# The top-16 attention layer run as one stream of 32 units instead of two batches of 16

## The edit

The units of both batches are numbered 0 to 31 and run through every engine as one stream, four units ahead of the step that consumes them, across the border of the batches. What stood between the batches is put between units. Batch 1's turn goes to steps 3 and 4 of batch 0 and its projection to steps 6 and 7, with the stores to DRAM behind them and the loads at steps 8 and 12; batch 0's output product and its addition to x go to steps 5 and 7 of batch 1, and the statistics of the next layer norm to step 8. The tokens of that norm are normalized after the last unit. The transposed weights move to a buffer of four in the upper half of `area` (seven before). The zeroing of rows of qs is done once, for batch 0. The last unit of batch 0 is no longer weighted by VectorE but by GpSimd as the others; unit 31 still is by VectorE. The 18 matmuls ahead of batch 1's projection (line 640) are left out.

The diff, cut to its core (renamed semaphore keys and unit numbers are left out):

```diff
@@ schedule
+    if ("post", "t2", 0) in out:
+        i, j = out.index(("post", "t2", 0)), out.index(("attn", "t2", 1))
+        out[i:j + 1] = [("attn", "t2", 1)] + out[i:j]
     return out
+WITHIN = [("turn", ATT["t2"]["ln"], 1), ("proj", "t2", 1), ("post", "t2", 0)]
+TURN_AT, PROJ_AT, POST_AT, STATS_AT = {3: 0, 4: 1}, {6: 0, 7: 1}, {5: 0, 7: 1}, 8
+def top_plan(b):
+    n = 2 * HP
+    units = list(range(B * n))
+    return units[:4] if b == 0 else [], [units[b * n + i + 4:b * n + i + 5] for i in range(n)]
+def unit_key(a, g):
+    return (a, g // (2 * HP), *divmod(g % (2 * HP), 2))
...
+        top_pr = area[:, 4096:8192].rearrange("p (r n) -> p r n", r=4)
+        def weights_at(a, n):
+            return top_pr[:, n % 4, :] if ATT[a]["kind"] == "top" else pr[:, n % RP, :]
@@ tensor
-            def ln(i, b):
-                for c in range(CC):
-                    k = open_slot(pe, ("ln", i, b, c))
+            def ln(i, b, cs=range(CC), slot=None):
+                for c in cs:
+                    k = open_slot(pe, ("ln", i, b, c), slot)
...
-            def proj(a, b):
+            def proj(a, b, ms=range(CC), slot=None):
...
-                        waits = b == 1 or a == "s1"
+                        waits = (b == 1 or a == "s1") and slot is None
...
                     side(ahead[i])
                     if qh and i > 1:
                         values(i - 3)
+                    if kind == "top" and b == 0 and i in TURN_AT:
+                        ln(ATT[a]["ln"], 1, (TURN_AT[i],), "third")
+                    if kind == "top" and b == 0 and i in PROJ_AT:
+                        proj(a, 1, (PROJ_AT[i],), "third")
+                    if kind == "top" and b and i in POST_AT:
+                        post(a, 0, (POST_AT[i],), "third")
                 values(len(steps) - 2)
-            def post(a, b):
+            def post(a, b, gs=range(2), slot=None):
...
             for s in sched:
-                run[s[0]](*s[1:])
+                if s not in WITHIN:
+                    run[s[0]](*s[1:])
@@ scalar
+                    held = 4 if kind == "top" else RP
+                    if n >= held:
+                        act.wait_ge(sem("pv"), (n - held) // 2 + 1)
...
                         top_side(ahead[i])
-                            top_exp(2 * HP - 1)
-                        if i >= 4 and i % 2 == 0:
-                            product_out(i // 2 - 2)
+                            top_exp(B * 2 * HP - 1)
+                        if i % 2 == 0 and (b or i >= 4):
+                            product_out(*divmod(b * HP + i // 2 - 2, HP))
+                        if b == 0 and i in TURN_AT:
+                            ln(ATT[a]["ln"], 1, (TURN_AT[i],))
+                        if b == 0 and i in PROJ_AT:
+                            split_evac("q", a, 1, PROJ_AT[i], L, ATT[a]["qb"])
@@ vector
-                if ("norm", i, b) not in relaxed:
...
+                if ("norm", i, b) not in relaxed and not stats_only:
+                    tokens_normalized(i, b)
+            def tokens_normalized(i, b):
+                prev = ln_calls.index(("ln", i, b)) - 1
+                if prev >= 0:
+                    filled(dve, (*ln_calls[prev], CC - 1))
+                dve.wait_ge(sem("rstd"), at("rstd", i, b))
+                for t in range(TB):
+                    dve.tensor_scalar(xn[:, t, :], x[:, b * TB + t, :], mv[:, t, 0:1], rstd[:, t:t + 1],
+                                      ALU.subtract, ALU.mult).then_inc(sem(xn_sem(i, b)), mark(xn_sem(i, b), i, b, t))
...
                     side(ahead[i])
                     if kind == "top":
+                        if b == 0 and i in TURN_AT:
+                            turn(ATT[a]["ln"], 1, (TURN_AT[i],))
+                        if b == 0 and i in PROJ_AT:
+                            split("q", a, 1, PROJ_AT[i], L)
+                        if b and i in POST_AT:
+                            update(a, 0, POST_AT[i], ATT[a]["gate"])
+                        if b and i == STATS_AT and ("norm", MLP["m2"]["ln"], 0) in sched:
+                            ln(MLP["m2"]["ln"], 0, stats_only=True)
                         continue
...
-                    tmp = onorm[:].rearrange("p (t c) -> p t c", t=4)
+                    tmp = (area[:, 0:1024] if (s, b) == ("t2", 0) else onorm[:]).rearrange("p (t c) -> p t c", t=4)
...
+                    if s == ("norm", MLP["m2"]["ln"], 0):
+                        tokens_normalized(*s[1:])
+                    elif s not in WITHIN:
+                        run[s[0]](*s[1:])
@@ gpsimd
-                for p in range(HP):
-                    units = (0, 1) if p < HP - 1 else (0,)
+                if b:
+                    return
+                pairs = B * HP
+                for q in range(pairs):
+                    units = (2 * q, 2 * q + 1) if q < pairs - 1 else (2 * q,)
...
-                elif s[0] == "proj":
+                elif s[0] == "proj" and s not in WITHIN:
                     proj(*s[1:])
@@ sync
+                    if kind == "top" and b == 0:
+                        if i in PROJ_AT:
+                            stack("q", a, 1, PROJ_AT[i], L)
+                        if i == 8:
+                            stack_in(sp, "q", a, 1, 0, L)
+                        if i == 12:
+                            stack_in(sp, "q", a, 1, 1, L)
```

More of the change, by code:

```diff
@@ L628, in ln @@
                     mm.then_inc(sem(f"full{k}"), 1)
-            def proj(a, b):
+            def proj(a, b, ms=range(CC), slot=None):
                 w, _, _ = att_views(a)
                 pe.wait_ge(sem("sp_" + a), at("sp_" + a, "all"))
-                for t, m in split_order(a):
+                for t, m in [tm for tm in split_order(a) if tm[1] in ms]:
                     lo = (0 if t == "q" else C) + m * P
-                    k = open_slot(pe, (t, a, b, m))
+                    k = open_slot(pe, (t, a, b, m), slot)
                     if (t, m) == ("q", 0):
-                        waits = b == 1 or a == "s1"
+                        waits = (b == 1 or a == "s1") and slot is None
                         for _ in range(18 if waits else 0):
@@ L658, in attn, with first_pass @@
                 nk = S if kind in ("cross", "top") else P
-                def first_pass(p, u):
+                def first_pass(p, u, b=b):
                     m = p // 4
@@ L667, in first_pass @@
                             pe.wait_ge(sem(landed("k", m, par)), at(landed("k", m, par), a, kb))
-                        pe.wait_ge(sem("mzero"), at("mzero", a, b))
+                        if kind != "top" or b == 0:
+                            pe.wait_ge(sem("mzero"), at("mzero", a, b))
                     k = open_slot(pe, ("p1", a, b, p, u), "third")
@@ L698, in side @@
                     for t in tasks:
-                        if t[0] == "t":
+                        if kind == "top":
+                            _, b_, p, u = unit_key(a, t)
+                            first_pass(p, u, b_)
+                        elif t[0] == "t":
                             turn(t[1])
@@ L706, in scores @@
                     if kind == "top":
-                        if (p, qh) == (HP - 1, 1):
+                        if (b, p, qh) == (B - 1, HP - 1, 1):
                             pe.wait_ge(sem("topl"), at("topl", a, b))
@@ L748, in values @@
                     o = sl[2 + 2 * (p % 2)][:, 0:512]
-                    e = [pr[:, step_no[(a, b, i + qh)] % RP, :].rearrange("p (j n) -> p j n", j=2) for qh in range(2)]
+                    e = [weights_at(a, step_no[(a, b, i + qh)]).rearrange("p (j n) -> p j n", j=2) for qh in range(2)]
                     for t4 in range(4) if kind == "win" else (0,):
@@ L760, in values @@
                     mm.then_inc(sem("pv"), mark("pv", a, b, i + 1))
-                start, ahead = side_plan(kind)
+                start, ahead = top_plan(b) if kind == "top" else side_plan(kind)
                 side(start)
@@ L777, in post @@
                     pe.wait_ge(sem(f"pack{g}"), at(f"pack{g}", a, b, HP - 2 + g))
-                for g in range(2):
-                    k = open_slot(pe, ("post", a, b, g))
+                for g in gs:
+                    k = open_slot(pe, ("post", a, b, g), slot)
                     for t in range(4):
@@ L984, in ckv, with ln @@
                     split_evac("k", a, "c", m, B * S, ATT[a]["kb"])
-            def ln(i, b):
+            def ln(i, b, cs=range(CC)):
                 if i in LN_MOD:
@@ L1047, in top_exp @@
-                def top_exp(n):
-                    act.wait_ge(sem("topv"), at("topv", a, b, n // 2, n % 2))
-                    if n == 0 and b == 0:
+                    for g in tasks:
+                        if g >= 3:
+                            act.wait_ge(sem("topw"), at("topw", *unit_key(a, g - 3)))
+                        src = filled(act, ("p1", *unit_key(a, g))).rearrange("p (j n) -> p j n", j=2)[:, :, 0:4 * S]
```

(104 more changed lines are left out.)

## What the kernel has to compute

```python
h = _ln(x) * (1 + sc_mca) + sh_mca
q = (h @ w_q + b_q).reshape(B, L, H, D)              # B=2, L=1024, H=16, D=16
kv = (ctx @ w_kv + b_kv).reshape(B, Lc, 2, H, D)     # Lc=77
scores = jnp.einsum('bqhd,bkhd->bhqk', q, k) / jnp.sqrt(D)
top_s, top_i = jax.lax.top_k(scores, TOPK)           # TOPK=16 of 77
attn = jax.nn.softmax(top_s, axis=-1)
vg = jnp.take_along_axis(v_bh[:, :, None, :, :], top_i[..., None], axis=3)
o = jnp.einsum('bhqk,bhqkd->bqhd', attn, vg).reshape(B, L, C)
x = x + (o @ w_co + b_co) * g_mca
h = _ln(x) * (1 + sc_mlp) + sh_mlp                   # then the gated MLP "m2"
```

## Baseline

| what | before |
|---|---|
| median time | 1837.99 us (1837.97 to 1846.25, 3 runs) |
| the profiled execution's own time, and its span | 1835.9 us, 1834.1 us |
| TensorE busy in the span | 1348.0 us (73%) |
| VectorE busy | 1231.3 us (67%) |
| ScalarE busy | 741.7 us (40%) |
| GpSimd busy | 516.6 us (28%) |
| mean granted TensorE clock | 0.811 of full speed |

### One profiled run, no edit

One profiled execution on the slowest core, in us unless ns is written; L12 is line 12 of the kernel. 1 busy time (PEld: TensorE's weight loads), 2 busy tenths in 40 slices (PEclk: granted clock), 3 DMA queues, 4 the chain that ended last, 5 costly groups with the idle time before them and its releaser, 6 DMA issues. The chain is left out here.

```text
span 1834.1 us, 25778 instructions
## 1 busy us (share of the span) xinstructions
PE 1348.0 (73%) x9181; PEld 711.4 (39%) x9181; DVE 1231.3 (67%) x3100; ACT 741.7 (40%) x1092; POOL 516.6 (28%) x382
## 2 busy tenths in 40 slices
PE   2586957778677787878886764454457997999997
PEld 2432711112311113325564542233234647655565
DVE  8567398884888856675538566995995874434443
ACT  0243125667056673345423232663662222333431
POOL 6344035001030004332306542773672600000000
PEclk9765868999789997658995857557558998799998
DMA  5422601000500003311033523003003200000000
GB/s 176 118 62 52 147 3 55 7 7 10 115 3 7 7 7 83 84 34 32 1 91 76 143 34 76 4 11 68 4 10 125 65 1 12 1 1 12 12 13 12
DMA packets 57857, 81.75 MB, mean 45 GB/s; under 512 B 18557, under 2 KB 29058, under 8 KB 57474
## 3 DMA queue, kind: packets, MB, share of 16 engines
q1 hardware_dynamic: 39826, 49.41, 10.0%
q10 hardware_dynamic: 14352, 19.15, 5.8%
q0 software_dynamic: 3552, 11.54, 2.0%
HBM read 52.05 MB, written 17.25 MB: 38 GB/s over the span
## 5 line engine op out<-in xcount | busy, mean ns | idle before, releaser
L1087 ACT ACTIVATE area<-psum 128x1024 f32<-128x1024 f32 (+1 forms) x352 | 345.7, 1028 | 378.0 <-PE psum L731 317.6
L1373 DVE TENSOR_REDUCE mhalves<-psum 128x2 f16<-128x1024 f32 x256 | 307.1, 1225 | 40.9 <-PE psum L674 35.2
L758 PE MATMUL psum<-area,vs 128*32 128x512 f32 (+1 forms) x1408 | 232.1, 739 | 5.6 <-ACT area L1087 5.5
L731 PE MATMUL psum<-qs,ks 49*128 49x512 f16 (+1 forms) x640 | 140.3, 450 | 68.7 <-DMA qs<-mt 24.2
L1728 POOL TENSOR_SCALAR vare<-mv 128x8 f32<-128x8 f32 x16 | 3.9, 245 | 573.1 <-DVE mv L1326 573.1
L674 PE MATMUL psum<-ks,qs 49*128 49x512 f16 x512 | 109.7, 429 | 72.1 <-ACT area L1087 48.9
L719 PE MATMUL psum<-identf,vs 128*77 128x128 f32 x256 | 63.1, 428 | 120.8 <-POOL vs L1785 120.8
L533 PE MATMUL psum<-ht,wm 128*128 128x512 f16 x576 | 130.6, 388 | 14.3 <-ACT area L1114 8.4
L731 PEld LDWEIGHTS psum<-qs,ks 49*128 49x128 f16 (+1 forms) x640 | 32.1, 104 | 264.5 <-issue 117.0
L1764 POOL MEMSET qs<- 1x4096 uint32 x10 | 35.0, 3503 | 331.1 <-PE psum L731 314.6
L1375 DVE TENSOR_REDUCE m<-psum 128x8 f16<-128x616 f32 (+1 forms) x96 | 88.3, 935 | 48.6 <-PE psum L682 47.8
(11 more groups left out here) (215 smaller groups left out, 2487.8 us busy)
## 6 DMA issues: line engine op xcount, KB each, us to landing
scratch<-area SPq DMA_DIRECT2D x28, 512.0 KB, 5.2
qs<-scratch ACTq DMA_DIRECT2D x90, 128.0 KB, 4.7
ht<-onorm SPq DMA_DIRECT2D x288, 32.0 KB, 2.0
ks<-scratch ACTq DMA_DIRECT2D x36, 128.0 KB, 7.0
qs<-scratch SPq DMA_DIRECT2D x30, 128.0 KB, 3.7
stage<-in_L_xcond_w_m_dram POOLq DMA_DIRECT2D x12, 256.0 KB, 3.3
stage<-in_L_xcond_e_w_dram POOLq DMA_DIRECT2D x12, 256.0 KB, 3.0
wm<-in_L_xcond_w_ada_dram SPq DMA_DIRECT2D x1, 2304.0 KB, 11.2
```

What stands on the lines that cost most here:

```text
L731: mm = pe.matmul(sl[k][0:nk, j * 512:(j + 1) * 512], ks[lo:lo + HALF, 2 * p + j, at_:at_ + nk], qs[lo:lo + HALF, p, qh * 512:(qh + 1) * 51 ...
L758: mm = pe.matmul(o[32 * c:32 * c + 32, :], vs[0:nk, vt, 2 * p + j, :], e[qh][0:nk, j, :], start=(kt == 0), stop=(kind != "self" or kt == T ...
L1087: act.activation(pr[0:nk, n % RP, :], src[0:nk, :], ACT.Exp, scale=SCALE).then_inc(free(("s", a, b, i)), 1)
L1373: dve.tensor_reduce(mhalves[:, p % 2, n, :, t:t + 1], src, AX.X, ALU.max, negate=True).then_inc(free(("p1", a, b, p, u)), 1)
```

## On the chip

Faster: a run takes 1.6% less time than it did.

The changed kernel takes 1809.79 us (median of 6, 1804.47 to 1814.74) where the kernel before takes 1836.88 us (median of 6): 27.1 us less. The ratio on record is 0.984 with a 95% interval of 0.9816 to 0.9865; the two medians alone divide to 0.985. The forecast was 1817 us with a range of 1810 to 1827 us, so the measured median lies just under the range. Direction and cause were forecast, and the gain was larger than the sum had it.

A forecast was written before the change was run, and what follows sets the result against it. VectorE was taken to set the pace inside a batch's units and to stop selecting between batches. Gains 21.9 + 1.6 less 3 us of stalls gave 20.5 us, from 1837.99 to about 1817 us, range 1810 to 1827 us.

The forecast's parts named there:

- hole less moved work: Between the batches: closing VectorE's 35.2 us hole, with its 13.3 us of work moved between units at full cost, returns 21.9 us.
- the term of 3 us (2 to 4 us): In the units: slots held until VectorE reaches them starve it around the second projection half and output products, 2 to 4 us.
- unit 15 weighted by GpSimd saves 1.6 us: End of batch 0: weighting unit 15 on GpSimd takes away VectorE's two 0.80 us passes, 1.6 us.
- normalizing the tokens hides behind the last unit: After the last unit: most of normalizing m2's tokens hides between VectorE's end at 1375.68 and TensorE's take-up at 1380.05 us.
- The way to a slower kernel: In the units: six inserted TensorE tiles each delay scores by a 6.4 us unit, 38 us, about 1853 us; slower 0.02.

## Afterwards

### Why the prediction was right in its cause and too small in its gain

The main cause of the 27.1 us is that VectorE no longer stands idle between the batches. Before, 35.2 us passed between its last work on unit 15 and its first on unit 16: 13.3 us of work that now stands between units, 2.7 us of normalizing m2's tokens, which now stands behind the last unit, and 19.3 us of waits. These waits are the first four lines of VectorE's waits in the units before (1135 to 1376 us; engine and line, what it waited for: us in total, times, longest):

```profile
DVE ht L1340 <- ACT area L1013: 9.7, 2, 8.7
DVE area L1299 <- ACT area L979: 5.7, 2, 4.1
DVE xn L1333 <- POOL rstd L1730: 2.3, 1, 2.3
DVE onorm L1501 <- PE psum L533: 1.6, 2, 1.0
DVE ks L1431 <- ACT vs L1056: 1.5, 2, 0.7
```

Now unit 16 follows unit 15 at once. Two runs show that this is the gain. With the turn and the projection put back between the batches, the output product left in its new place, the hole returned with 41.1 us, 36.1 us of it idle, and the kernel took 1846.45 us against 1809.79 us, 36.7 us more; by its trace about 6 us of that lie in GpSimd's weighting of unit 15, which in that run holds up the turn. With 19.4 us of extra VectorE work inside the units it took 19.3 us longer, so that engine sets the pace there, and 13.3 us of moved work cost their length.

**The step "hole less moved work", 35.2 - 13.3 = 21.9 us, held.** The two traces give 240.7 us for the 32 units before and 216.4 us after, 24.3 us less. The other 2.4 us are the corrected values of the next two terms, but for 0.4 us.

**The step that failed is the term of 3 us (2 to 4 us) for VectorE starved around the second projection half and the output products: it was mis-sized.** The mechanism is there: TensorE does stand before a slot that VectorE empties only behind a whole unit. The waits of the trace after show it:

```profile
PE psum L746 <- DVE area L1551: 9.9, 2, 5.6
...
PE psum L556 <- DVE area L1338: 5.1, 1, 5.1
...
PE psum L650 <- DVE ht L1384: 4.7, 1, 4.7
```

But hardly any of those waits was handed on. VectorE's own waits in the units of the trace after are these two, the first new, the second one of two that the kernel before had:

```profile
DVE area L1338 <- ACT area L1013: 0.7, 1, 0.7
DVE ks L1473 <- ACT vs L1089: 0.7, 1, 0.7
```

The term is 0.74 us, not 3, and it fell at the second projection half, where the forecast had put a part of it; beside the output products the trace shows no wait of VectorE. What absorbed the rest is that the scores are made ahead of the unit that needs them. In the trace after, a unit's scores were copied to SBUF 1.4 us or more, mostly 2 to 5 us, before VectorE took them up, with one exception, behind the second projection half:

```profile
1206.83 5.25 PE L556 MATMUL psum<-ht,wa 128*128 128x512 f16 x12 [5.15 <-DVE area L1338]
...
1213.39 1.28 DVE L1338 SCALAR_TENSOR_TENSOR area<-psum,cols,area 128x1024 f16<-128x1024 f32 x1 [0.74 <-ACT area L1013]
...
1214.09 0.68 ACT L1075 ACTIVATE ks<-psum 128x616 f32<-128x616 f32 x1
...
1214.80 1.22 DVE L1442 MAX8 ks<-ks 128x8 f32<-128x77 f32 x8
```

There the copy (line 1075) ended at 1214.77 us and VectorE began the unit at 1214.80 us: the lead was used up. A faster clock isn't what kept this wait short, since TensorE ran that projection half at the low one, as its stretch shows (columns as on the page before: length, busy of PE, PEld, DVE, ACT and POOL, granted clock, DMA):

```profile
1206.80:1212.00 5.20, 5.17 (x13) 1.95 (x14) 5.10 (x43) 0.00 (x0) 3.24 (x2) 0.51 0.41 129
```

Around the inserted work the clock did rise. TensorE's timeline from the trace after, ahead of the projection and behind its second half:

```profile
1187.15 1.91 PE L746 MATMUL psum<-identf,vs 128*77 128x128 f32 x8
...
1211.90 1.05 PE L746 MATMUL psum<-identf,vs 128*77 128x128 f32 x8
```

Eight transposes take 1.91 us ahead of the projection and 1.05 us behind it. From 1195 to 1220 us, the stretch that holds the projection, the mean granted clock is 0.77; in the kernel before it was 0.50 in these 25 us. This fits what the Trainium skill ("TensorE: Matmul & The Clock Gate", Part 1: The HAM clock gate) says, that the gate passes half or all of the pulses according to how busy TensorE has been: 1.91 to 1.05 us is nearly the ratio of the two levels, 1.2 and 2.4 GHz. Whether VectorE would have waited beside the output products at the low clock throughout wasn't tried.

**The step "unit 15 weighted by GpSimd saves 1.6 us" was too small.** It counted VectorE's two passes of 0.80 us and left out the wait for ScalarE (0.74 us) and the sums ahead of them. By the trace before, VectorE's last match-replace of unit 15 ended at 1234.80 us and its last pass at 1237.73 us, 2.9 us; unit 15's sums, now taken together with unit 14's, bring about 0.2 us of that back. The term is 2.7 us.

**The step "normalizing the tokens hides behind the last unit" held.** From VectorE's last weighting to the MLP's first matmul the way took 20.9 us before and 19.3 us after. No gain should be read into the 1.6 us: the same way took 20.2 us with the border put back, and 19.9 us and 21.5 us with more work for VectorE and for TensorE, where nothing of it was changed.

With the two terms put right the sum is 21.9 + 2.7 - 0.7 = 23.9 us, where the traces have 24.3 us in the units. Taken from 1837.99 us, those 24.3 us give 1813.7 us, which lies within the range given. The measured median lies another 4 us lower, and where these come from stays open: the two profiled executions differ by 24.7 us, and no stretch that the change touches shows more than the 24.3 us in the units and the doubtful 1.6 us behind them. The untouched rest of the program took between 433.2 and 439.8 us in the six profiled executions, and the untouched part ahead of the units between 1131.4 and 1137.2 us. Executions of the kernel before range from 1829.05 us, at a mean granted clock of 0.818, to 1849.20 us at 0.813 and 1848.51 us at 0.807. A range that ended 7 us below the forecast left little room for this scatter beside the doubt about the stalls.

**The way to a slower kernel,** each inserted product holding the units back by a whole unit, did not come about: TensorE's waits of up to 5.6 us stayed inside the lead of the scores, but for the 0.74 us at the second projection half, where nothing of the lead was left.

### What to carry to other kernels

Where one engine sets the pace of a long run of equal units, a break between two runs costs its whole length less the work that this engine does in it; bring the next run's preparation, above all a chain with a trip through DRAM, into the run before, and count the moved work of the pacing engine in full and that of the others at little. Before pricing stalls of a shared buffer, ask how far ahead of the pacing engine the producer works: a wait of the producer that is shorter than its lead costs nothing, and here one inserted product used the lead up. And moving a piece that isn't the first link of the break's chain need not bring anything by itself: with the output product moved but the turn and the projection left at the border, the kernel took 1846.45 us, no faster than the kernel before with 1839.04 us.

### What the runs showed of the hardware that was not expected

More work made TensorE faster: with the score matmuls issued three times, 448 more in 210 us of units, its granted clock there was 0.66 instead of 0.57, and its busy time rose by 3.6 us only, so adding matmuls to a stretch at the low clock is a poor dose. Also, ScalarE's DMA issues hold up its own work: with the border put back, nine loads and their waits kept its queue for 10.60 us, and the copy of scores that were ready began at least 2.5 us late (1276.01 us after 1273.54 us). In the kernel before the same nine loads kept it for 10.64 us.
